# Merged node phase: inverse degrees by a transfer to all partitions, the last bias written by ScalarE

## The diff under test

The inverse degrees of layer 1 were split into three bf16 parts, and TensorE spread them over the partitions with a matmul against ones, into bank 1. Now they lie in DRAM as one f32 row for each group, SyncE brings that row to all 128 partitions, and VectorE multiplies from SBUF. The last product's bias was accumulated by a matmul against ones. Now ScalarE copies it into bank 3 ahead of the products, in a stage `last_bias` of lag 9 at the end of its list, and TensorE waits for the new semaphore `ob`.

```diff
@@ -133,13 +134,14 @@
         b_below = sb("b_below", [P, 1])
         ln_g = sb("ln_g", [P, 2])
         ln_b = sb("ln_b", [P, 2])
-        BL0, BAGG, BO = 0, D, 2 * D
-        BUPD, BMSG = BO + D, BO + 2 * D
+        BL0, BAGG = 0, D
+        BUPD, BMSG = 2 * D, 3 * D
         BLN = BMSG + D
         NB = BLN + D
         bias3 = sb("bias3", [P, NB], BF16)
         bmsg_k = sb("bmsg_k", [3 * K + 3, ROWS], BF16)
         b_hid = sb("b_hid", [P, HID])
+        b_out = sb("b_out", [P, D])
         g3 = sb("g3", [P, 2, D])
         b3 = sb("b3", [P, 2, D])
         stat = sb("stat", [P, 3, K, 6])
 
@@ -272,9 +274,12 @@
 
         node = Arena(base)
         xin = node("xin", [P, 8, K, D])
+        sums = node("sums", [P, 8, ROWS])
+        overlaid = node.at
+        inv3 = node("inv3", [3, 8, ROWS], BF16)
         xres = node("xres", [P, 4, K, D])
-        sums = node("sums", [P, 8, ROWS])
-        inv3 = node("inv3", [3, 8, ROWS], BF16)
+        node.at = overlaid
+        inv_all = node("inv_all", [P, 8, ROWS])
         xT = node("xT", [P, 4, ROWS])
         nT = node("nT", [P, 4, ROWS])
         for i, name in enumerate(("b_self", "b_neigh", "layer_bias")):
@@ -505,9 +510,11 @@
                 return inv_d[name].rearrange("(g a) n -> g a n", a=3)
 
 
-            for at, name in enumerate(("l0", "l3", "l1")):
+            for at, name in enumerate(("l0", "l3")):
                 sp.wait_ge(s_parts, at + 1)
                 sp.dma_start(rows_by_group(name), parts[name][:, :, :]).then_inc(s_partst, 16)
+            sp.wait_ge(s_parts, 3)
+            sp.dma_start(inv_d["l1"], inverse[:, :]).then_inc(s_partst, 16)
             sp.wait_ge(s_parts, 4)
             for i in range(3):
                 sp.dma_start(linked_d.rearrange("(g a k) p -> g a (k p)", a=3, k=K)[:, i, :], linked[:, :]).then_inc(s_partst, 16)
@@ -552,7 +559,13 @@
                         sp.dma_start(buf[0:count, slot, :], table[bass.ds(i * count, count), :]).then_inc(semaphore, 16)
                     return fetch
 
-                KINDS = {"rows": fetch_rows, "sums": lambda buf, table: fetch_block(buf, table, P),
+                def fetch_row_to_all(buf, table):
+                    def fetch(i, slot, semaphore):
+                        sp.dma_start(buf[:, slot, :], table[bass.ds(i, 1), :].rearrange("a n -> (a n)").partition_broadcast(P))\
+                          .then_inc(semaphore, 16)
+                    return fetch
+
+                KINDS = {"all": fetch_row_to_all, "rows": fetch_rows, "sums": lambda buf, table: fetch_block(buf, table, P),
                          "inv": lambda buf, table: fetch_block(buf, table, 3), "link": lambda buf, table: fetch_block(buf, table, 3 * K)}
 
                 def load(i, q, slot):
@@ -588,7 +601,7 @@
             nodes("d1", 4, [("rows", xin, x1_d), ("sums", sums, sum_d["l0b"]), ("inv", inv3, inv_d["l0"])], ["tx", "nT"],
                   [("rows", xres, t["x"], "ra", "res", 7)], "norm", xa_d, 14)
             edges("l1", 5)
-            nodes("d2", 6, [("rows", xin, xa_d), ("sums", sums, sum_d["l1"]), ("inv", inv3, inv_d["l1"]), ("link", link3, linked_d)],
+            nodes("d2", 6, [("rows", xin, xa_d), ("sums", sums, sum_d["l1"]), ("all", inv_all, inv_d["l1"]), ("link", link3, linked_d)],
                   ["res", "nT", "mm"], [("sums", sums2, sum_d["l2"], "ra", "hm", 2)], "norm", xc_d, 13)
             edges("l3a", 7)
             nodes("d3a", 8, [("sums", sums, sum_d["l3a"]), ("inv", inv3, inv_d["l3"])], ["nT"], [("rows", xin, xc_d, "ra", "mm", 1)],
@@ -889,6 +902,9 @@
                 dve.drain()
                 dve.reciprocal(inverse[:, :], degree[:, :])
                 dve.drain()
+                if name == "l1":
+                    dve.sem_inc(s_parts, 1)
+                    return
                 dve.tensor_copy(parts[name][:, 0, :], inverse[:, :])
                 dve.drain()
                 dve.tensor_tensor(remain[:, :], inverse[:, :], parts[name][:, 0, :], ALU.subtract)
@@ -1160,6 +1176,12 @@
                     dve.scalar_tensor_tensor(out=res[:, slot % 4, :, :], in0=rows_of(2), scalar=0.0,
                                              in1=xin[:, slot, :, :], op0=ALU.max, op1=ALU.add).then_inc(s["res"].sem, 1)
 
+                def mean(i, q, slot):
+                    loaded(s, q, slot, 4)
+                    if later(i, 4):
+                        dve.wait_ge(*s["mm"](i - 3))
+                    dve.tensor_tensor(nT[:, slot % 4, :], sums[:, slot, :], inv_all[:, slot, :], ALU.mult).then_inc(s["nT"].sem, 1)
+
                 def hidden(i, q, slot):
                     dve.wait_ge(*s["hm"](i + 1))
                     if later(i, 4):
@@ -1183,7 +1205,7 @@
                     dve.scalar_tensor_tensor(out=res_b[:, slot % 4, :, :], in0=xb[:, slot, :, :], scalar=2.0,
                                              in1=rows_of(3), op0=ALU.mult, op1=ALU.add).then_inc(s["res2"].sem, 1)
 
-                pipeline(dve, GROUPS, 8, [(last_residual, 10), (hidden, 6), (residual, 2), (average(s, 1, None, 4, 1), 1), (hidden_norm, 8)] +
+                pipeline(dve, GROUPS, 8, [(last_residual, 10), (hidden, 6), (residual, 2), (mean, 1), (hidden_norm, 8)] +
                          row_stats((7, 1, hid, s["hst"]), (3, 0, res, s["var"]), (11, 2, res_b, s["o2"]), behind=0))
 
             def d3(phase, layer):
@@ -1342,8 +1364,15 @@
                         last = act.activation(hidT[:, slot % 2, h, :], ps[:, 6 + h, :], ACT.Silu, bias=ln_b[:, h:h + 1], scale=ln_g[:, h:h + 1])
                     last.then_inc(s["hT"].sem, 1)
 
+                def last_bias(i, q, slot):
+                    if later(i, 1):
+                        act.wait_ge(*s["res2"](i))
+                    act.activation(ps[:, 3, :].rearrange("p (k d) -> p k d", k=K),
+                                   b_out[:, :].rearrange("p (a d) -> p a d", a=1).to_broadcast([P, K, D]), ACT.Copy).then_inc(s["ob"].sem, 1)
+
                 pipeline(act, GROUPS, 8, [(silu, 9), (copy_xbT, 5), (copy_xT(s, 1), 1), (norm("d2", xb, "xb", "res2"), 4),
-                                          (norm("d2", xout, "norm", None, res_b, 2, "rstd2"), 12)])
+                                          (norm("d2", xout, "norm", None, res_b, 2, "rstd2"), 12),
+                                          (last_bias, 9)])
 
             def d3(phase, layer):
                 s = node_s[phase]
@@ -1598,11 +1627,6 @@
                         last = pe.transpose(ps[:, 0, k * P:(k + 1) * P], xin[:, slot, k, :], ident[:, :])
                     last.then_inc(s["tx"].sem, 1)
 
-                def spread_one(i, q, slot):
-                    if later(i, 1):
-                        pe.wait_ge(*s["nT"](i))
-                    pe.matmul(ps[:, 1, :], ones_bf[0:3, :], inv3[:, slot, :], start=True, stop=True).then_inc(s["iv"].sem, 1)
-
                 def products(i, q, slot):
                     pe.wait_ge(*s["xT"](i + 1))
                     pe.wait_ge(*s["nT"](i + 1))
@@ -1647,9 +1671,7 @@
 
                 def last_products(i, q, slot):
                     pe.wait_ge(*s["hT"](i + 1))
-                    if later(i, 1):
-                        pe.wait_ge(*s["res2"](i))
-                    bias(3, BO, K, D)
+                    pe.wait_ge(*s["ob"](i + 1))
                     for k in range(K):
                         c = slice(k * P, (k + 1) * P)
                         for h in range(2):
@@ -1657,7 +1679,7 @@
                                              stop=(k == K - 1 and h == 1), skip_group_check=True)
                     last.then_inc(s["o"].sem, 1)
 
-                pipeline(pe, GROUPS, 8, [(last_products, 10), (turn_hidden, 9), (hidden, 6), (turn_again, 5), (products, 2), (turn, 1), (spread_one, 1)])
+                pipeline(pe, GROUPS, 8, [(last_products, 10), (turn_hidden, 9), (hidden, 6), (turn_again, 5), (products, 2), (turn, 1)])
 
             def d3(phase, layer):
                 s = node_s[phase]
```

More of the change, by code:

```diff
@@ L107, in program @@
         rec_d = {n: dram(f"records_by_{n}", (P * TILES, width), I32) for n, width in RECORD.items()}
-        inv_d = {n: dram(f"inverse_{n}", (GROUPS * 3, ROWS), BF16) for n in ("l0", "l1", "l3")}
+        inv_d = {n: dram(f"inverse_{n}", (GROUPS * 3, ROWS), BF16) for n in ("l0", "l3")}
+        inv_d["l1"] = dram("inverse_l1", (GROUPS, ROWS))
         linked_d = dram("linked", (GROUPS * 3 * K, P), BF16)
@@ L248, in program @@
         low_hit = front("low_hit", [P, 4, ROWS], BF16)
-        parts = {n: front(f"parts_{n}", [GROUPS, 3, ROWS], BF16) for n in ("l0", "l1", "l3")}
+        parts = {n: front(f"parts_{n}", [GROUPS, 3, ROWS], BF16) for n in ("l0", "l3")}
         class Window:
@@ L383, in node_totals @@
                     "d1": "root0 tx xT add iv nT mm act x2 y res var rstd norm",
-                    "d2": "root0 tx xT iv nT mm res var rstd xb txb xbT hm hc hst root1 hrs hn th hT o res2 o2 root2 rstd2 norm",
```

(3 more changed lines are left out.)

## The computation

```python
# layer 1: mean of the messages over a node's edges, then one update
messages = x[col] @ W_msg + b_msg
msg_sum = segment_sum(messages, row)
h_agg = msg_sum / max(counts, 1.0)[:, None]
h = relu(concat([x @ W_lin + b_lin, h_agg]) @ W_upd + b_upd)
x = layernorm(x + h)
# layer 2
aggregated = segment_sum(edge_attr, dst)
h = concat([x, aggregated]) @ W1 + b1
h = silu(layer_norm(h, ln_g, ln_b))
x = layernorm(x + (x + h @ W2 + b2))
```

## The kernel as it stood

| | before |
|---|---|
| median of 3 runs | 4513.1 us (4506.58 to 4513.69) |
| the profiled execution's own time | 4503.03 us |
| its span | 4501.2 us |
| mean granted TensorE clock | 0.936 |
| busy over the whole span: TensorE / VectorE / ScalarE / GpSimd | 82% / 76% / 48% / 66% |
| the turns of the hidden rows in `d2` start | 2112.6 to 3096.1 us |
| 2400 to 2800 us: TensorE / VectorE / ScalarE / GpSimd busy | 393.13 / 341.38 / 217.61 / 228.34 us |
| one spread of inverse degrees (L1604), mean | 384 ns |
| one bias matmul (L1540) in this phase, mean | 395 ns |
| one 512-wide copy by ScalarE (L1301), mean | 597 ns |

### Profiler output for the unedited kernel

How to read it: one execution, slowest core, us unless ns; L and a number is a source line. 1 busy time by engine, 2 the same in 40 slices (tenths; PEclk the granted TensorE clock), 3 DMA queues, 4 the chain that set the end, 5 groups by cost and what they waited for, 6 DMA issues and landing times.

```text
span 4501.2 us, 90161 instructions
## 1 busy us (share of the span) xinstructions
PE 3695.1 (82%) x18750; PEld 2280.3 (51%) x18858; DVE 3427.7 (76%) x13253; ACT 2165.3 (48%) x4510; POOL 2949.2 (66%) x3411
## 2 busy tenths in 40 slices
PE   4774999997789997777999999996787774788776
PEld 1322444785335554335888888884234442334443
DVE  8896653567655777545888888888887888878898
ACT  0000467332266887443555555553255562366666
POOL 4764642676776998774555555555775776757787
PEclk6877999998899998999999999998899997999998
DMA  3334566885357885444444444342477773567776
GB/s 84 98 87 80 174 221 230 272 279 172 106 185 251 258 270 184 145 153 138 124 132 129 131 126 130 126 124 76 145 225 230 231 236 117 177 217 258 230 237 195
DMA packets 522514, 785.80 MB, mean 175 GB/s; under 512 B 127956, under 2 KB 182883, under 8 KB 522043
## 3 DMA queue, kind: packets, MB, share of 16 engines
q1 hardware_dynamic: 305178, 506.78, 35.4%
q10 hardware_dynamic: 162769, 169.41, 11.2%
q0 software_dynamic: 54096, 104.47, 8.2%
HBM read 468.04 MB, written 311.51 MB: 173 GB/s over the span
## 4 chain that ended last, share of the span: by engine, by line
PE 41%; DVE 20%; POOL 14%; issue 13%; DVEq 6%; DMA 4%; POOLq 1%; ACT 1%; SPq 0%; ACTq 0%
PE ps L1497 14%; POOL got L685 6%; DVEq L68 5%; DVE stat L1079 5%; POOL records_by_dst L635 4%; PE ps L1635 4%; PE ps L1636 4%; DVE hit L1027 3%; POOL x2T L701 2%; PE ps L1614 2%; PE ps L1645 2%; POOL rstd L721 2%; DVE nT L1120 2%; PE ps L1557 2%; PE ps L1556 2%
## 5 line engine op out<-in xcount | busy, mean ns | idle before, releaser
L721 POOL TENSOR_TENSOR rstd<-vare,neg_half 128x4 f32<-128x4 f32 x686 | 698.0, 1017 | 487.4 <-DVE vare L1092 486.5
L1497 PE MATMUL ps<-hit,got 128*128 128x512 bf16 x1148 | 458.3, 399 | 238.6 <-DVE hit L1027 114.8
L1266 ACT ACTIVATE evac<-ps 128x512 f32<-128x512 f32 x392 | 234.1, 597 | 678.4 <-PE ps L1497 669.8
L1497 PE MATMUL ps<-hit,rest 128*128 128x512 bf16 x1148 | 459.4, 400 | 100.4 <-DVE hit L1027 97.3
L1120 DVE TENSOR_TENSOR nT<-sums,ps 128x512 f32<-128x512 f32 x490 | 335.7, 685 | 267.6 <-PE ps L1535 179.6
L685 POOL DMA_INDIRECT got<-nodes_l,sorted_by_dst x392 | 400.1, 1021 | 160.9 <-issue 108.7
L1497 PE MATMUL ps<-hit,tail 128*128 128x512 bf16 x1148 | 456.8, 398 | 1.4 <-issue 0.2
L1497 PEld LDWEIGHTS ps<-hit,got 128*128 x1172 | 118.6, 101 | 587.4 <-issue 492.0
L1251 ACT ACTIVATE ps<-zeros 128x512 f32<-128x512 f32 x588 | 344.3, 598 | 29.2 <-SPq L418 8.1
L685 POOL DMA_INDIRECT got_pair<-in_x,sorted_by_dst x196 | 199.7, 1019 | 199.7 <-PE ps L1497 128.1
L1291 ACT ACTIVATE aff<-ps,shift,rstd 128x128 f32<-128x128 f32 x784 | 291.2, 449 | 38.4 <-POOL shift L724 38.4
(11 more groups left out here) (276 smaller groups left out, 10192.6 us busy)
## 6 DMA issues: line engine op xcount, KB each, us to landing
nodes_l<-xout SPq DMA_DIRECT2D x196, 256.0 KB, 3.0
xin<-nodes_l SPq DMA_DIRECT2D x196, 256.0 KB, 2.7
sums<-sums_l SPq DMA_DIRECT2D x196, 256.0 KB, 2.8
sums_l0a<-evac_pair ACTq DMA_DIRECT2D x98, 256.0 KB
sums_l<-evac_pair ACTq DMA_DIRECT2D x98, 256.0 KB
sums<-sums_l0a SPq DMA_DIRECT2D x98, 256.0 KB
sums_l0b<-evac ACTq DMA_DIRECT2D x98, 256.0 KB
sums<-sums_l0b SPq DMA_DIRECT2D x98, 256.0 KB
```

The source lines that it names most:

```text
L721: pool.tensor_tensor(rstd[:, n, at, :], vare[:, n, at, :], neg_half[:, :], ALU.pow)\
L1266: act.activation(w.evac[h][:, slot, :], ps[:, BANKS * h + g % BANKS, :], ACT.Copy).then_inc(s["out"].sem, 1)
L1497: last = pe.matmul(into, part.rearrange("p a d -> p (a d)"), w.hit[:, i % w.hits, :], start=False, stop=False, skip_group_check=True)
```

## Timing with the edit

The kernel now needs 12.2% more time.

The changed kernel takes 5061.68 us (median of 8 runs, 5053.6 to 5063.97) against 4508.54 us for the kernel before on the same chip (8 runs, 4503.08 to 4513.69). The ratio is 1.1222, with a 95% interval of 1.1210 to 1.1235: 553 us slower. The profiled execution spans 5052.7 us, 551.5 us more than before.

A forecast was written before the change was run, and what follows sets the result against it. The prediction took TensorE to bound the merged node phase. It summed 4513 + 355 (longer period) + 19 (lower clock) to about 4885 us, between 4840 and 4970, with a chance of 0.94 for slower.

The forecast's parts named there:

- TensorE stops for ScalarE's bias: Merged node phase: last products wait for ScalarE's bias, placed last behind copy and eight norm activations; TensorE idle 4.33 us a group.
- the ring: Merged phase: the step's turn feeds ScalarE, whose bias releases the next step; period 9.50 + 4.33 = 13.83 us.
- this term: Merged phase: period 3.6 us longer in each of 98 groups, 355 us in all.
- The clock costs 2% of the phase, 19 us: Merged phase: TensorE, a third idle, may be granted somewhat less clock; 2% of its 930 us, 19 us.
- The wider transfer of the inverse degrees and the multiply from SBUF cost nothing: Merged phase: wider load and multiply replace the spread matmul on other engines; the sum holds no time for them.
- The way to the other side: Strongest way to a faster end: ScalarE's bias runs a whole step ahead, nobody waits; about 4450 us, faster given 0.04.
- the 0.65 us a group: TensorE work dropped per group: spread of the inverse degrees, 0.33 us, and bias matmul, about 0.32 us.
- The base of 10.21 us a group: Merged phase before the change: one group of 512 nodes, from one turn of the hidden rows to the next, 98 groups.
- the sum: Whole kernel: 4513 + 355 for the longer period + 19 for the clock, about 4885 us.

## Review

### Why the prediction was wrong: the wait was sized right, the clock was not

The main cause of the 553 us is the place of one instruction. ScalarE's write of the last product's bias stood at the end of its list, behind the copy of the turned input and eight norm activations, and TensorE could not start its last products before it. With the same write moved ahead of that copy and nothing else changed, the kernel took 4515.18 us, where the change took 5061.68 us and the kernel before 4509.36 us in that comparison.

Point by point:

- **TensorE stops for ScalarE's bias: right, and of the right size.** The prediction read ScalarE's free moment from the timeline of the kernel before, put the bias there, and got a stop of 4.33 us a group. The trace of the changed kernel has 4.33 us, or 4.41, in nearly every step. With the clock held up by matmuls that fill the wait, the ring took 13.87 us a group in the stretch read (2703.63 to 2717.50 us, start to start of the last products), where 13.83 were forecast, and the kernel 4847.93 us, 339 us more than before, where this term, the wait net of the dropped work, had been put at 355.
- **The clock costs 2% of the phase, 19 us: the step that failed.** It was taken as a thin loss spread over all work, with no row behind the 2%. In the changed kernel the granted clock is 0.50 in the later part of each stop and over all 16 last products, which took 3.54 us in place of 1.78 in the step read; the turn of the hidden rows behind them took 1.46 in place of 1.09. That is 1.76 + 0.37 = 2.13 us a group. Filling the wait with idle matmuls, which adds work, made the kernel 214 us faster, so the term is 214 us and not 19; the one step read gives 2.13 x 98, about 209 us. The trace of the kernel before already showed what such a stop leaves (below the list).
- **The wider transfer of the inverse degrees and the multiply from SBUF cost nothing: right for the whole time.** With the bias done by the matmul again and these kept, the kernel took 4514.83 us, a ratio of 1.0008 (0.9997 to 1.0019). The multiply takes 681 ns, and took 687 before.
- **The way to the other side, an early bias that keeps the 0.65 us a group and ends at 4450 us: most of it could not have come.** With the bias early, and so no stop for it, the kernel took 4515.18 us, 0.14% more than before. TensorE then waits about 0.5 us a group for VectorE's hidden norm. In the kernel before, two rings had nearly the same length: TensorE's own list, 10.15 us, and the one from its first products over VectorE's residual, mean and hidden norm back to its turn of the hidden rows, 10.21 us in the stretch read. The prediction looked at the first alone. With the early bias the first is about 9.5 us, but the median step was still 10.01, so an ordinary step gained only 0.19 us, and four long steps at the rounds of the kernel's loop (15.8 to 16.2 us, before 12.3 to 14.4) lost that again.
- **The base of 10.21 us a group** came from one stretch, and it fits: the median step before was 10.20 us, and with the wait filled the ordinary steps took 13.8 to 13.9. What the sum overstates is the number of such steps. The last seven of the phase, in which the first stages have no group left, took 5.5 to 9.4 us before and 7.8 to 11.4 with the wait filled, and the first three 12.3 with the wait filled; there the wait cost less than 3.6 us. This is why the term came to 339 us and not 355.

The price of the clock could have been read before the change was run. In the kernel before, four stops of 2.07 to 2.71 us stand in this phase, and behind the two longest the 16 last products took 3.15 and 3.32 us, where the chain of an ordinary step has 1.78. The third of the stops, in the timeline of TensorE, then as a stretch with its granted clock (0.50, third number from the end). Before:

```profile
2689.15 0.60 PE L1540 MATMUL ps<-bias,ones_bf 128*128 128x512 bf16 x1 [2.62 <-issue]
2689.55 3.31 PE L1656 MATMUL ps<-w_o,hidT 128*128 128x128 f32 x16
```

```profile
2689.15:2692.30 3.15, 3.15 (x14) 3.06 (x15) 3.08 (x21) 0.77 (x3) 1.23 (x2) 0.50 0.24 71
```

An estimate from that step puts the clock's term at (3.15 - 1.78) x 98 = 134 us for the products alone, and the sum at 4513 + 355 + 134 = 5002 us.

What stays open: why the four long steps grew. The profile names no releaser for TensorE's stop in them. They took 12.3 to 14.4 us before, 15.8 to 16.2 with the early bias and 17.2 to 18.6 with the bias by a matmul; both of the latter kernels have the wider transfer, and no run shows whether that is the reason. These steps are also the main reason that the two kernels are not faster than the kernel before, although their ordinary steps are 0.2 us shorter.

### What to carry to other kernels

Before an operation moves to an engine with idle time, ask where in that engine's order it goes: draw the ring from the instruction that its list waits for, through its place in the list, to whoever waits for it. ScalarE was busy only 218 of 400 us, and yet at the end of its list the write made TensorE stop for 4.33 us in every group; ahead of its copy of the turned input TensorE's ordinary steps had no stop for the same write.

When a change makes TensorE stop in each step of a ring, price the stop twice: once for its length, and once for the work right behind it at half clock. Here the second was 214 us beside 339. Look in the trace of the kernel before for a stop of like length, and read the granted clock behind it.

Taking work off the busiest engine shortens the step only down to the next ring: 0.65 us taken off TensorE's list gave 0.19 us here. Look for the wait that appears where the work was taken out, and for the few steps that a mean or a single stretch hides.

### What the runs showed of the hardware

The clock fell inside the stop, not after it. In the step read the grant was 0.98 over the first 2.4 us, in which TensorE did nothing but end a turn, 0.50 over the stretch from 2710.40 us on, and 0.50 through 3.52 us of unbroken matmuls behind it. In this step, steady work brought it back only after the last products were through.

Shorter stops left it alone in the steps shown: 1.27 us in the kernel with the bias ahead of the norms, and 1.73 us left over in the one with the filled wait, both with a grant of 1.00 before and behind. Stops in between went either way: in the kernel before, the 16 products took 2.64, 1.79, 3.15 and 3.32 us behind stops of 2.07, 2.22, 2.62 and 2.71 us, where the chain of an ordinary step has 1.78.

Work whose result nobody reads can so make a kernel faster: 12 matmuls more in each of 98 groups, 214 us less.
